# Relation table of the last layer: three parts side by side in one product, summed on VectorE

**Profiler page.** The page is one execution under the profiler, slowest core; times in us unless marked ns, Lnnn a source line. Parts: engine busy times, 40 slices in busy tenths (PEclk is TensorE's granted clock), DMA queues, the critical chain, the costliest instruction groups (busy, mean ns, idle before and its releaser), DMA issues. The chain is left out here.

```text
span 5510.4 us, 78172 instructions
## 1 busy us (share of the span) xinstructions
PE 4180.5 (76%) x24413; PEld 3010.9 (55%) x24413; DVE 3403.6 (62%) x7823; ACT 1145.2 (21%) x2547; POOL 2835.6 (51%) x2551
## 2 busy tenths in 40 slices
PE   6785666666678277777777787699985599997994
PEld 5674555555557023333333356588874366665994
DVE  8774555555555466777767756798876455123445
ACT  7683111111110322222222201211102011110002
POOL 0000777777760676666666400777722456561223
PEclk9898777777779567777777769899998666685555
DMA  4231111111113211111111113322224233341225
GB/s 112 62 94 55 38 37 37 39 36 37 37 43 83 106 33 41 40 39 39 41 41 39 33 44 94 110 70 70 69 77 139 77 91 93 91 102 43 71 71 122
DMA packets 364113, 357.90 MB, mean 65 GB/s; under 512 B 168432, under 2 KB 256034, under 8 KB 363738
## 3 DMA queue, kind: packets, MB, share of 16 engines
q1 hardware_dynamic: 225914, 236.54, 14.9%
q0 software_dynamic: 75264, 65.18, 6.3%
q10 hardware_dynamic: 62560, 51.34, 2.8%
HBM read 234.85 MB, written 130.78 MB: 66 GB/s over the span
## 5 line engine op out<-in xcount | busy, mean ns | idle before, releaser
L1047 POOL DMA_INDIRECT edges_got<-x,cols_dst x784 | 876.4, 1118 | 392.8 <-issue 226.3
L794 PE MATMUL edges_sums<-zero_b 128*128 128x512 bf16 x1658 | 556.3, 441 | 179.7 <-PEq L62 132.6
L865 PEld LDWEIGHTS edges_sums<-edges_win,edges_step_hot 128*128 128x128 f32 x4704 | 586.3, 196 | 45.1 <-issue 8.0
L865 PE MATMUL edges_sums<-edges_win,edges_step_hot 128*128 x4704 | 572.2, 276 | 5.5 <-DVE edges_step_hot L831 3.0
L1432 POOL DMA_INDIRECT edges_got<-x,cols_src x392 | 406.1, 1036 | 274.7 <-PE edges_turned L1457 140.8
L2200 POOL TENSOR_TENSOR acc<-acc,norm_inv 128x896 f32<-128x896 f32 x76 | 153.5, 2033 | 712.9 <-DVE norm_inv L2149 537.5
L1267 POOL DMA_INDIRECT edges_got<-x,cols_dst x392 | 444.9, 1135 | 123.7 <-issue 119.3
L735 POOL DMA_INDIRECT sorted_src<-edges_moved,edges_place x392 | 441.6, 1126 | 123.5 <-issue 122.4
L935 POOL DMA_INDIRECT edges_got<-y,cols_dst x392 | 399.8, 1020 | 166.0 <-issue 166.0
L642 DVE CUSTOM_DVE_ANT_0 edges_picked<-edges_found,edges_lo_hot 128x256 bf16<-128x256 f32 x392 | 165.0, 421 | 436.7 <-DMA sorted_src<-edges_moved,edges_place 430.2
L794 PEld LDWEIGHTS edges_sums<-zero_b 128*128 128x128 bf16 x1658 | 154.4, 112 | 504.2 <-issue 447.9
(11 more groups left out here) (391 smaller groups left out, 8531.7 us busy)
## 6 DMA issues: line engine op xcount, KB each, us to landing
edges_win<-msgs SPq DMA_DIRECT2D x294, 256.0 KB
x<-acc ACTq DMA_DIRECT2D x84, 448.0 KB
msgs<-edges_outs SPq DMA_DIRECT2D x294, 128.0 KB, 1.7
edges_keys<-step_keys SPq DMA_DIRECT2D x98, 256.0 KB
sums_win<-msgs SPq DMA_DIRECT2D x98, 256.0 KB
edges_got<-x,cols_dst POOLq DMA_INDIRECT x1176
prepare_xin<-xpad SPq DMA_DIRECT2D x98, 128.0 KB, 2.2
y<-prepare_yw SPq DMA_DIRECT2D x98, 128.0 KB, 1.7
```

What stands on the lines that cost most here:

```text
L794: pe.matmul(bank, lhsT=n.zero_b[:], rhs=n.zero_b[:, 0:1].broadcast_to([P, WIN * D]), start=True, stop=False, skip_group_check=True)
L865: mm = pe.matmul(rows_of(sums[w % 2])[:, bass.ds(at[WIN + i], D)], lhsT=hot[:, w % 2, i, :], rhs=rows_of(win[:, w % SLOTS])[:, bass.ds(at[ ...
L1047: pool.indirect_dma_start(out=got[:, m, c, end * D:(end + 1) * D], out_offset=None, in_=rows, in_offset=bass.IndirectOffsetOnAxis(ap=n.col ...
```

**Old kernel.**

- time, median of 3 runs: 5487.14 us (5481.05 to 5491.3)
- the profiled execution's own time: 5512.13 us
- its span: 5510.4 us
- granted TensorE clock, mean over the span: 0.763
- TensorE matmul busy: 4180.5 us (76%)
- VectorE busy: 3403.6 us (62%)
- ScalarE busy: 1145.2 us (21%)
- GpSimd busy: 2835.6 us (51%)

**Computes.**

```python
def _L3_gnn_ref(H, W_node, W_rel, attvec, rel_emb, src, dst, rel, num_nodes):
    Wh = H @ W_node.T
    Wr = rel_emb[rel] @ W_rel.T              # 200 relations
    h_i = Wh[src]
    h_j = Wh[dst]
    a = attvec[0]
    e_ij = h_i @ a[:D] + h_j @ a[D:2 * D] + Wr @ a[2 * D:]
    e_ij = jax.nn.leaky_relu(e_ij, NEG_SLOPE)
    ...                                       # softmax over the edges of one src
    msg = h_j + Wr
    H_out = jax.ops.segment_sum(alpha[:, None] * msg, src, num_segments=num_nodes)
    return H_out
...
x = _layernorm(x + _L3_gnn_ref(x, ..., src, dst, edge_type_200, 50000), axis=-1)
```

**Patch.** A tile's one-hots are now multiplied with all three parts of the table side by side (195 columns), once for each half; the node product is added to the first 65 columns, last. VectorE sums the three blocks from PSUM into `outs`, which is now 65 columns wide; ScalarE copies the score term from there, and the store reads 64 of each 65 columns. The zero products of this pass are gone, but for one ahead of each `expand`. A tile's place in the PSUM tile grows from 65 to 256 columns (LO = 256).

```diff
-        outs = sb("outs", [P, 4, G, D])
+        outs = sb("outs", [P, 4, G, A])
-        msg = [ps(f"msg{m}", [P, G, A]) for m in range(2)]
+        msg = [ps(f"msg{m}", [P, G, LO]) for m in range(2)]
@@ store_rows
-                sp.dma_start(n.msgs[:, g * G:(g + 1) * G, :].rearrange("p t d -> p (t d)"),
-                             rows_of(outs[:, g % 4])).then_inc(msgs_out[g % 4], 16)
+                sp.dma_start(n.msgs[:, g * G:(g + 1) * G, :],
+                             outs[:, g % 4, :, 0:D]).then_inc(msgs_out[g % 4], 16)
@@ tensor
-            spread_by = [0]
-
-            def stir(times):
-                w = spread_by[0]
-                if w < WINDOWS:
-                    if w >= 2:
-                        pe.wait_ge(spread_summed, w - 1)
-                    rouse(pe, n, rows_of(spread[w % 2]), times)
@@ turn
-                stir(1)
@@ weigh
                     pe.wait_ge(outs_made, g - 1)
-                    pe.wait_ge(near_made, g - 1)
                 for c in range(G):
                     edges = slice(c * P, (c + 1) * P)
-                    pe.matmul(msg[g % 2][:, c, :], lhsT=feat[:, g % 2, edges], rhs=n.node_w[:], start=True, stop=False)
                     for h in range(2):
-                        for part in range(3):
-                            mm = pe.matmul(msg[g % 2][:, c, :], lhsT=hot[:, g % 2, h, edges], rhs=n.rel_rows[:, h, part, :],
-                                           start=False, stop=(h == 1 and part == 2))
+                        pe.matmul(msg[g % 2][:, c, 0:3 * A], lhsT=hot[:, g % 2, h, edges],
+                                  rhs=n.rel_rows[:, h].rearrange("r s d -> r (s d)"), start=(h == 0), stop=False,
+                                  skip_group_check=True)
+                    mm = pe.matmul(msg[g % 2][:, c, 0:A], lhsT=feat[:, g % 2, edges], rhs=n.node_w[:], start=False, stop=True,
+                                   skip_group_check=True)
                 mm.then_inc(msg_made, 1)
-                stir(STIR)
@@ expand
-                rouse(pe, n, rows_of(spread[w % 2]), AWAKE if w % 16 == 2 else STIR)
+                rouse(pe, n, rows_of(spread[w % 2]), 1)
@@ scalar
-            def copy_rows(g):
-                act.wait_ge(msg_made, g + 1)
-                if g >= 4:
-                    act.wait_ge(msgs_out[g % 4], 16 * (g // 4))
-                nc.scalar.copy(near[:, g * G:(g + 1) * G], msg[g % 2][:, :, D]).then_inc(near_made, 1)
-                nc.scalar.copy(outs[:, g % 4], msg[g % 2][:, :, 0:D]).then_inc(outs_made, 1)
-
-            in_turn([(copies, 2), (copy_rows, 4)])
+            def copy_near(g):
+                act.wait_ge(outs_made, g + 1)
+                nc.scalar.copy(near[:, g * G:(g + 1) * G], outs[:, g % 4, :, D]).then_inc(near_made, 1)
+
+            in_turn([(copies, 2), (copy_near, 5)])
@@ vector
+            def sum_parts(g):
+                dve.wait_ge(msg_made, g + 1)
+                if g >= 4:
+                    dve.wait_ge(msgs_out[g % 4], 16 * (g // 4))
+                    dve.wait_ge(near_made, g - 3)
+                nc.vector.tensor_reduce(outs[:, g % 4], msg[g % 2][:, :, 0:3 * A].rearrange("p c (s d) -> p c d s", s=3),
+                                        AX_X, ALU.add).then_inc(outs_made, 1)
+
-            in_turn([(own_scores, 0), (hots, 1), (node_hots, 1), (add_spread, 3)])
+            in_turn([(own_scores, 0), (hots, 1), (node_hots, 1), (add_spread, 3), (sum_parts, 4)])
```

More of the change, by code:

```diff
@@ L1465, in weigh @@
                     pe.wait_ge(outs_made, g - 1)
-                    pe.wait_ge(near_made, g - 1)
                 for c in range(G):
                     edges = slice(c * P, (c + 1) * P)
-                    pe.matmul(msg[g % 2][:, c, :], lhsT=feat[:, g % 2, edges], rhs=n.node_w[:], start=True, stop=False)
                     for h in range(2):
-                        for part in range(3):
-                            mm = pe.matmul(msg[g % 2][:, c, :], lhsT=hot[:, g % 2, h, edges], rhs=n.rel_rows[:, h, part, :],
-                                           start=False, stop=(h == 1 and part == 2))
+                        pe.matmul(msg[g % 2][:, c, 0:3 * A], lhsT=hot[:, g % 2, h, edges],
[3 more added lines that the diff above has]
+                                   skip_group_check=True)
                 mm.then_inc(msg_made, 1)
-                stir(STIR)
             def expand(w):
-                spread_by[0] = w + 1
                 pe.load(regs[0:WIN], n.slots[0:1, w, 0:WIN])
```

**Estimate beforehand.** At 0.50 clock, products of about 3.75 us plus a gap of 2.7 to 3.25 us, gated by VectorE's sum, bound a group at 6.4 to 7.0 us; likeliest 6.7 against 6.74, 5 us less: 5,482 us, range 5,400 to 5,513.

**Outcome.** The kernel now needs 0.56% more time.

| kernel | time, median (lowest to highest) | ratio, 95% interval |
|---|---|---|
| before | 5487.45 us (5481.05 to 5491.3) | |
| changed | 5516.65 us (5513.99 to 5524.93) | 1.0056 [1.004, 1.0072] |

The changed kernel is slower by 29 us, 0.56%. Its profiled execution took 5513.99 us. The difference is clear of the noise: no recorded execution of the kernel before, the later ones included, took longer than 5512.61 us, and the fastest of the changed one took 5513.99 us.

The account below looks back on a forecast made before the run.

Parts of the forecast that it names:

- the clock would stay at 1.2 GHz: Last layer's edge pass: with the stream thinner, granted clock expected at 0.50 nearly throughout, against a mean of 0.68.
- the order of events: Edge pass: VectorE's sum follows one-hots, node one-hots and score update, ending 1.6 us after the products, and gates later products.
- this chain: VectorE after a group's products: 1.6 us of earlier work, then the sum, with handovers a gap of 2.7 to 3.25 us.
- the products' term: TensorE in the edge pass at 0.50: a group's products fall from 4.26 to about 3.75 us.
- the base: Edge pass before the change: 661 us, 6.74 us for each of 98 groups, against which the new group was set.
- The gap after the products: TensorE between two groups' products, gated by VectorE's sum: 2.7 to 3.25 us with handovers.
- the likeliest group of 6.7 us: Edge pass: most likely time per group within 6.4 to 7.0 us at 0.50, 5 us less in all.
- strongest way to the other side: Edge pass: clock stays at 0.50 and the strided sum takes 1.5 us or more; 7.0 us a group, 5,512 us.
- a slow sum: VectorE's sum of 780 elements at 1.5 us by the strided reduction, instead of 0.95 us by those along unit stride.
- The rival with full clock: Edge pass at full clock: GpSimd's gathers pace a group at 5.3 to 5.9 us; kernel about 5,390 us.

**Why the prediction was wrong.**

The forecast was 5 us less, and the result is 29 us more. That the clock would stay at 1.2 GHz once most zero products were gone was right: it was 0.50 in the whole pass. So was the order of events: the new sum closes a chain on VectorE that ends after TensorE's own work.

**The main cause.** The kernel is slower because TensorE waits for VectorE's new sum of the three blocks: 94.1 us in the edge pass of 670 us, 0.96 us in a steady group of 6.88 us. The products of group g+2 need the sum of group g, and VectorE's order has that sum behind one-hots that wait for the products of group g+1, so it comes a group late, 2.5 us after the latest products. With the sum moved ahead of the one-hots, nothing else changed and the clock still at 0.50, the sum comes one group earlier, the wait is gone, and the kernel took 5412.44 us in place of 5516.65 us: 104 us less, and 75 us less than the kernel before. The place of one instruction eats all that the change frees, and 29 us more. The forecast had this chain, and put its gap at 2.7 to 3.25 us; it did not see that another place for the sum would have removed it.

**What the zero products were worth.** It depends on the rest of the schedule. Taken out of the kernel before, but for one a group, they left it 32 us faster (5454.72 us): the pass went from 645 us at a granted clock of 0.71 to 604 us at 0.50, in one trace of each. At 1.2 GHz they had made a group of 7.48 us out of one of 6.19. Put back into the changed kernel, they made it 27 us faster (5489.52 us). There they cost less at 1.2 GHz, 7.47 us against 6.88, since part of them runs while TensorE would wait for the sum, and in exchange part of the groups run at full clock in 5.21 us. So the 29 us read in two ways from the same four times (5487.45 us before, 5454.72, 5516.65 changed, 5489.52): the scheme of products and sum costs 2 us and the missing zero products 27 us; or the missing zero products gain 33 us and the scheme costs 62 us. The wait for the sum stands behind both: without it the scheme is 42 us faster than the old one at the same clock of 0.50 (5412.44 against 5454.72 us).

**Where those 42 us lie.** Not in the relation products, but right behind them: the eight spread products take 0.40 us a group in the new scheme and 0.75 us in the old one, 38.7 us against 72.4 us over the pass. They take their places from registers. In the old scheme the sequencer's register operations for them ran from 4707.0 to 4707.9 us, when the group's products were already ending; in the changed kernel they were done 1.1 us before the products ended. The new scheme has 16 products and 16 weight loads a group fewer ahead of them, which fits, but no run changes that alone. In the changed kernel this gain does not show in the time, as TensorE waits for the sum anyway.

**The first step that failed: the products' term.** The forecast had a group's products fall from 4.26 to 3.75 us at 1.2 GHz. They take 4.2 us, 1.06 us a tile in both forms. The six narrow products of a tile stream 390 columns, and the two wide ones stream 390 columns: an estimated 0.33 us at 1.2 GHz for both, and a measured 0.44 us for both. The 16 weight loads a group that were saved shorten the products by nothing that can be seen at 1.2 GHz. The forecast set a measured 0.44 us for the narrow form against an ideal 0.33 us for the wide one; with the same sum done for both it would have found no difference. The Trainium skill, in "TensorE: Matmul & The Clock Gate" (Back-to-back issue gap), has the gap between two products of a stream grow with their columns. The traces agree as far as the columns go, with 1.06 us a tile in both forms at 0.50. At full clock a tile took 0.66 us in the old form and 0.64 us in the new one. The 0.45 us a group too little come to 44 us over 98 groups.

**The second: the base.** The forecast set its group of 6.4 to 7.0 us against 6.74, read from one profiled execution at 5512 us, 25 us above the median. A second profiled execution of the same kernel, at 5492.4 us, had its pass at 6.58 us a group, with a granted clock of 0.71 and not 0.68. With 6.84 us a group measured for the changed kernel, 0.26 us times 98 groups is 26 us of the 29; against 6.74 the same group would have given 10 us. So the base accounts for 16 us of the 35 us by which the forecast of 5,482 us was too low.

**What held.** The gap after the products was 2.7 us, the lower end of the 2.7 to 3.25 us given, and about 0.3 us under what the likeliest group of 6.7 us supposed, which offset part of the products' error; the sum took 0.97 us, near the 0.95 us that the reductions along unit stride gave (512 elements in 686 ns, 896 in 1071 ns), and not 1.5. With products of 4.2 us and that gap the forecast's own sum gives 6.9 us a group. Its strongest way to the other side, 7.0 us a group and 5,512 us, is close to what happened, but by luck of the number: it came by the products and the base, not by a slow sum. The measured 5516.65 us lies 4 us above the range. The rival with full clock, GpSimd's gathers pacing a group at 5.3 to 5.9 us and about 5,390 us, lay below the forecast's own lower bound of 5,400 us; it is what the kernel with both the zero products and the sum moved ahead came to, at 5.6 us a group and 5387.55 us.

**Left open.** What of the change makes the register operations of the spread come earlier, and why the clock rose to 0.84 with the zero products and the sum moved ahead, and to 0.71 with the same zero products otherwise. A third buffer for the messages, which would also take the sum off the path, was not tried.

**What to carry to other kernels.**

When work moves to an engine that runs its stages in a fixed order, look up what stands ahead of it there, what that waits for, and which group's result comes out: the same 0.97 us sum, one group earlier, was worth 104 us. Merging products that stream the same columns did not shorten the products at 1.2 GHz, so count the columns of both forms before crediting saved weight loads, and hold a measured time against a measured one, not against an ideal one. What was shorter in the merged scheme was the register-addressed work behind the products; that the merging did it fits the traces and is not shown. Where the granted clock moves between its levels, take the base from more than one execution, and try zero products anew whenever the waits around them change: in this one pass they lost 32 us, gained 27 us and, measured on two chips, gained 25 us.

**What the runs showed of the hardware.**

- With one zero product a group in place of five or more, the granted clock was 0.50 through the whole pass in three kernels, though TensorE's busy share was 98%, 97% and 84%: 593 of 604 us in the old scheme with the zero products out.
- With the same zero products the mean clock of the pass was 0.68 and 0.71 in two executions of the kernel before, 0.71 with the new products, and 0.84 with the new products and the sum moved ahead.
- Six bf16 products of 65 columns and two of 195 take the same time, 0.44 us a tile at 1.2 GHz, with a weight load for each product.
- Eight small products with places from registers took 0.75 us where the sequencer's register operations for them started only as the products ahead ended, and 0.40 us where these operations were done 1.1 us before the products ahead ended, both at 0.50.
- A VectorE reduction over three blocks 65 elements apart in PSUM, 128 x 780, took 971 ns, near the 955 ns on the line between the reductions along unit stride of 512 elements in 686 ns and of 896 in 1071 ns. A reduction of 1,024 elements from SBUF with a step of 64 elements took 1944 ns.
